# First layer of a four-layer graph network: undivided probabilities, turned reciprocals, scores one round ahead, four stages

## What was changed

In the first layer the exponentials go to the transposes undivided. The reciprocals of one graph's row totals are taken in one instruction, GpSimd repeats each over the 32 columns of its head (`spread`), TensorE turns that into the layout of the product (`turn_shares`), ScalarE copies it out of PSUM (`share`), and VectorE multiplies the product with the values by it on the way out of PSUM (`divided`), in place of ScalarE's copy. The probabilities keep two rounds in place of four. On TensorE the scores of the next round alternate head by head with the transposes of this round, and the first round of the next graph is scored at the end of the step. The output's norm moves into the stage b3, so there are four stages in place of five. GpSimd, not VectorE, applies both norms. The two aggregations of moments are separated from the statistics before them. The diff, cut to the new side of the first layer (the lines taken out stand in the listing above):

```diff
+    def apply_on_pool(self, nc, pool, out, tile, b):
+        pool.wait_ge(self.ready, b.n + 1)
+        for t in range(TILES):
+            last = nc.gpsimd.tensor_scalar(out[:, t * DIM:(t + 1) * DIM], tile(t), self.rstd[:, b.par, t:t + 1],
+                                           self.shift[:, b.par, t:t + 1], ALU.mult, ALU.add)
+        return last
...
+    LAGS = 4
+    ON_ACT = {0: 1, 2: 2, 3: 3}
...
+        low = k.sb("low", [P, 2, HEADS])
+        prob = k.sb("prob", [P, 2, HEADS, NODES])
+        total = k.sb("total", [P, 2, TILES, HEADS])
         rtotal = k.sb("rtotal", [P, TILES, HEADS])
         probT = k.sb("probT", [P, 2, TILES, HEADS, 2 * P])
+        spread = k.sb("spread", [P, TILES, HEADS, HDIM])
+        share = k.sb("share", [P, NODES])
         oT = k.sb("oT", [P, NODES])
         y = k.sb("y", [P, ROW])
...
         @block.gpsimd
...
             def step(found):
+                b0, _, _, b3 = found
+                if b3:
+                    pool.wait_ge(s["rtotal_ready"], b3.n + 1)
+                    if b3.n >= 1:
+                        pool.wait_ge(s["share_psum"], b3.n)
+                    nc.gpsimd.tensor_scalar(spread[:], rtotal[:].unsqueeze(3).broadcast_to([P, TILES, HEADS, HDIM]),
+                                            1.0, 1.0, ALU.mult, ALU.mult).then_inc(s["spread_ready"], 1)
                 if b0:
+                    if b0.n >= 2:
                         pool.wait_ge(s["masked"], b0.n - 1)
                     pool.dma_start(adj[:, b0.par, :].rearrange("p (t m) -> p t m", m=NODES),
                                    dram["adj"][b0.n:b0.n + 1, :, :].rearrange("b (t p) m -> p (b t) m", p=P)
                                    ).then_inc(adj_got[b0.par], 16)
+                    norm.on_pool(nc, pool, b0, s["h_ready"], b0.n)
+                    if b0.n >= 1:
+                        pool.wait_ge(s["hT_psum"], b0.n)
+                    norm.apply_on_pool(nc, pool, h, x_tiles(X, b0), b0).then_inc(s["h_ready"], 1)
                 if b3:
+                    if b3.n == 0:
                         pool.wait_ge(rows_got, 16)
+                    post.on_pool(nc, pool, b3, s["yn_ready"], b3.n)
+                    if b3.n >= 1:
+                        pool.wait_ge(s["yg_ready"], b3.n)
+                    post.apply_on_pool(nc, pool, yn, lambda t: y[:, t * DIM:(t + 1) * DIM], b3
+                                       ).then_inc(s["yn_ready"], 1)
+                    pool.wait_ge(s["yn_ready"], b3.n + 1)
                     nc.gpsimd.tensor_tensor(yg[:], yn[:], gamma, ALU.mult).then_inc(s["yg_ready"], 1)
+                    pool.wait_ge(s["yg_ready"], b3.n + 1)
                     nc.gpsimd.tensor_tensor(yb[:], yg[:], beta, ALU.add).then_inc(s["yb_ready"], 1)
+                    pool.wait_ge(s["yb_ready"], b3.n + 1)
+                    nc.gpsimd.tensor_tensor(x_rows(X, b3), x_rows(X, b3), yb[:], ALU.add
                                             ).then_inc(s["x_updated"], 1)
+            over_steps(pool, step, LAGS)
...
         @block.vector
         def _(dve):
+            def masked_scores(b, nt, hd):
+                if not b:
+                    return
+                g = 4 * b.n + nt
+                if nt == 0 and hd == 0:
+                    dve.wait_ge(s["masked"], b.n + 1)
+                dve.wait_ge(s["score_psum"], 4 * g + hd + 1)
+                if g >= 1:
+                    dve.wait_ge(s["exp_ready"], 4 * (g - 1) + hd + 1)
+                nc.vector.tensor_tensor_reduce(score[:, hd, :], psS[:, hd, :],
+                                               away[:, b.par, nt * NODES:(nt + 1) * NODES], 1.0, FAR,
+                                               ALU.add, ALU.min, low[:, g % 2, hd:hd + 1]).then_inc(s["score_ready"], 1)
+            def evacuate(b, nt, hd):
+                if not b:
+                    return
+                dve.wait_ge(s["probT_psum"], 4 * (4 * b.n + nt) + hd + 1)
+                if b.n >= 1:
+                    dve.wait_ge(s["pv_done"], 2 * (b.n - 1) + nt // 2 + 1)
+                nc.vector.tensor_copy(probT[:, nt // 2, :, hd, (nt % 2) * P:(nt % 2 + 1) * P],
+                                      psT[:, hd % 2, :, :]).then_inc(s["probT_dve"], 1)
...
+            def reciprocals(b):
+                dve.wait_ge(s["exp_ready"], 16 * b.n + 16)
+                if b.n >= 1:
+                    dve.wait_ge(s["spread_ready"], b.n)
+                nc.vector.reciprocal(rtotal[:], total[:, b.par, :, :]).then_inc(s["rtotal_ready"], 1)
+            def divided(b):
+                dve.wait_ge(s["pv_done"], 2 * b.n + 2)
+                dve.wait_ge(s["share_ready"], b.n + 1)
+                if b.n >= 1:
+                    dve.wait_ge(s["proj_psum"], b.n)
+                nc.vector.tensor_tensor(oT[:], psO[:], share[:], ALU.mult).then_inc(s["oT_ready"], 1)
+            def values(b):
+                if b.n == 0:
+                    dve.wait_ge(rows_got, 16)
+                dve.wait_ge(s["v_psum"], b.n + 1)
+                if b.n >= 2:
+                    dve.wait_ge(s["pv_done"], 2 * (b.n - 1))
+                nc.vector.tensor_tensor(V[:, b.par, :], psW[:], bv, ALU.add).then_inc(s["v_ready"], 1)
+            def mask(b):
+                dve.wait_ge(adj_got[b.par], 16 * (b.pair + 1))
+                if b.n >= 2:
+                    dve.wait_ge(s["score_ready"], 16 * (b.n - 1))
+                nc.vector.tensor_scalar(away[:, b.par, :], adj[:, b.par, :], 0.0, BIG, ALU.is_equal,
+                                        ALU.mult).then_inc(s["masked"], 1)
+            def outputs(b):
+                dve.wait_ge(s["proj_psum"], b.n + 1)
+                if b.n >= 1:
+                    dve.wait_ge(s["yn_ready"], b.n)
+                nc.vector.tensor_tensor(y[:], psW[:], bo, ALU.add).then_inc(s["y_ready"], 1)
             def step(found):
+                b0, b1, b2, b3 = found
+                masked_scores(b2, 0, 0)
                 if b0:
                     dve.wait_ge(x_got[b0.par], 16 * (b0.pair + 1))
+                    norm.moments_of(nc, dve, x_tiles(X, b0), b0)
+                masked_scores(b2, 0, 1)
                 if b0:
+                    norm.aggregates(nc, dve, b0)
+                masked_scores(b2, 0, 2)
                 if b3:
+                    reciprocals(b3)
+                masked_scores(b2, 0, 3)
+                evacuate(b2, 0, 1)
+                masked_scores(b2, 1, 0)
+                if b1:
+                    low_half(b1, "q", qhi, qlo, w["bqs"][:, 0:1])
+                masked_scores(b2, 1, 1)
+                masked_scores(b2, 1, 2)
+                if b3:
+                    divided(b3)
+                masked_scores(b2, 1, 3)
+                evacuate(b2, 1, 1)
+                masked_scores(b2, 2, 0)
+                if b1:
+                    low_half(b1, "k", khi, klo, w["bk"][:, 0:1])
+                masked_scores(b2, 2, 1)
+                if b1:
+                    mask(b1)
+                masked_scores(b2, 2, 2)
+                if b1:
+                    values(b1)
+                masked_scores(b2, 2, 3)
+                evacuate(b2, 2, 1)
+                masked_scores(b2, 3, 0)
+                masked_scores(b2, 3, 1)
+                if b3:
+                    outputs(b3)
+                masked_scores(b2, 3, 2)
+                if b3:
+                    dve.wait_ge(s["y_ready"], b3.n + 1)
+                    post.moments_of(nc, dve, lambda t: y[:, t * DIM:(t + 1) * DIM], b3)
+                masked_scores(b2, 3, 3)
+                evacuate(b2, 3, 1)
+                if b3:
+                    post.aggregates(nc, dve, b3)
+            over_steps(dve, step, LAGS)
...
             def exponentials(b, nt, hd):
+                if not b:
+                    return
                 g = 4 * b.n + nt
                 act.wait_ge(s["score_ready"], 4 * g + hd + 1)
+                if g >= 2:
+                    act.wait_ge(s["probT_psum"], 4 * (g - 2) + hd + 1)
+                if nt == 0 and hd == 0 and b.n >= 2:
+                    act.wait_ge(s["rtotal_ready"], b.n - 1)
+                nc.scalar.activation(prob[:, g % 2, hd, :], score[:, hd, :], ACT.Exp, bias=low[:, g % 2, hd:hd + 1],
+                                     scale=-1.0, accum_out=total[:, b.par, nt, hd:hd + 1]).then_inc(s["exp_ready"], 1)
...
+            def rectify(b):
+                act.wait_ge(s["hT_psum"], b.n + 1)
+                if b.n >= 1:
+                    act.wait_ge(s["v_psum"], b.n)
+                nc.scalar.activation(hT[:], psW[:], ACT.Relu).then_inc(s["hT_ready"], 1)
+            def shares(b):
+                act.wait_ge(s["share_psum"], b.n + 1)
+                if b.n >= 1:
+                    act.wait_ge(s["oT_ready"], b.n)
+                nc.scalar.activation(share[:], psW[:], ACT.Copy).then_inc(s["share_ready"], 1)
             def step(found):
...
+                b0, b1, b2, b3 = found
+                evacuate(b3, 3, 2)
+                exponentials(b2, 0, 0)
```

(209 more changed lines are left out.)

159 lines of the change are left out of this document (14 added, 145 removed).

## What the kernel has to compute

```python
q, k, v = (x @ W.T + b).reshape(Bx, Nx, H, D).transpose(0, 2, 1, 3)   # for Wq, Wk, Wv
attn = jnp.einsum('bhnd,bhmd->bhnm', q, k) * scale
attn = jnp.where(adj[:, None, :, :] == 0, NEG, attn)
attn = jax.nn.softmax(attn, axis=-1)
out = jnp.einsum('bhnm,bhmd->bhnd', attn, v)
out = out.transpose(0, 2, 1, 3).reshape(Bx, Nx, C)
out = out @ Wo.T + bo
mu, var = jnp.mean(out, axis=-1, keepdims=True), jnp.var(out, axis=-1, keepdims=True)
return (out - mu) * jax.lax.rsqrt(var + EPS) * gamma + beta
```

## Baseline

| what | before |
|---|---|
| time, median of 3 runs | 1152.71 us (1150.47 to 4391.33) |
| profiled execution: its own time | 1152.19 us |
| profiled execution: span | 1150.4 us |
| granted TensorE clock, mean | 0.925 |
| busy over the span | PE 78%, DVE 77%, ACT 66%, POOL 60% |
| first copy of a product to `att_oT`, and last | 79.7 us, 465.8 us (16 in all) |

### Profiler output for the unedited kernel

How to read it: one execution, slowest core, us unless ns; L and a number is a source line. 1 busy time by engine, 2 the same in 40 slices (tenths; PEclk the granted TensorE clock), 3 DMA queues, 4 the chain that set the end, 5 groups by cost and what they waited for, 6 DMA issues and landing times. The chain is left out here.

```text
span 1150.4 us, 21120 instructions
## 1 busy us (share of the span) xinstructions
PE 892.7 (78%) x6054; PEld 692.6 (60%) x6084; DVE 891.2 (77%) x2636; ACT 763.9 (66%) x1683; POOL 693.0 (60%) x996
## 2 busy tenths in 40 slices
PE   2588888888888888477777749898989898667775
PEld 1365555555555555256666637676777777556665
DVE  2678888888888887478888438889898987679993
ACT  1577777777777778187777437656666654288884
POOL 1346666666666668566565368676767674134543
PEclk9988888889888889689999869999999999789998
DMA  6544334444443420243232022121212120001111
GB/s 150 106 100 96 85 84 90 88 88 90 88 89 84 89 64 10 39 72 56 41 53 37 1 37 38 19 38 19 38 19 38 19 38 1 0 10 38 29 38 37
DMA packets 61506, 62.03 MB, mean 54 GB/s; under 512 B 7632, under 2 KB 48592, under 8 KB 61264
## 3 DMA queue, kind: packets, MB, share of 16 engines
q0 software_dynamic: 25344, 25.17, 15.3%
q1 hardware_dynamic: 36048, 35.52, 12.1%
HBM read 56.46 MB, written 4.19 MB: 53 GB/s over the span
## 5 line engine op out<-in xcount | busy, mean ns | idle before, releaser
L232 POOL TENSOR_SCALAR att_prob<-att_prob,att_rtotal 128x512 f32<-128x512 f32 x256 | 173.6, 696 | 112.1 <-DVE att_rtotal L300 112.1
L394 ACT ACTIVATE att_prob<-att_score,att_low 128x512 f32<-128x512 f32 x256 | 183.7, 720 | 72.7 <-DVE att_low L285 72.7
L285 DVE CUSTOM_DVE_ANT_0 att_score<-att_psS,att_away 128x512 f32<-128x512 f32 x256 | 170.1, 682 | 44.3 <-PE att_psS L479 26.7
L1034 DVE COPY_PREDICATED kinds_chosen<-kinds_is_kind,kinds_psS 128x256 f32<-128x256 uint16 x384 | 135.3, 439 | 37.9 <-PE kinds_psS L1159 36.4
L492 PE MATMUL att_psT<-all_kept,att_prob 128*128 128x128 f32 x1024 | 149.9, 291 | 16.5 <-ACT att_probT L401 14.0
L492 PEld LDWEIGHTS att_psT<-all_kept,att_prob 128*128 128x128 f32 x1024 | 126.7, 150 | 52.4 <-issue 34.5
L401 ACT ACTIVATE att_probT<-att_psT 128x512 f32<-128x512 f32 x192 | 111.2, 587 | 27.8 <-PE att_psO L506 16.3
L1157 PE MATMUL kinds_psS<-kinds_hhi,kinds_ahi 128*128 128x512 f32 x256 | 116.2, 454 | 3.2 <-DVE kinds_not_first L1066 1.7
L479 PE MATMUL att_psS<-att_ks,att_qs 96*128 96x512 f32 x256 | 95.1, 485 | 11.2 <-DMA att_ks<-att_klo 8.6
L1159 PE MATMUL kinds_psS<-kinds_hhi,kinds_alo 128*128 128x512 f32 x256 | 100.8, 394 | 0.0
L1158 PE MATMUL kinds_psS<-kinds_hlo,kinds_ahi 128*128 128x512 f32 x256 | 100.1, 391 | 0.0
(11 more groups left out here) (131 smaller groups left out, 2180.8 us busy)
## 6 DMA issues: line engine op xcount, KB each, us to landing
att_adj<-in_adj POOLq DMA_DIRECT2D x16, 512.0 KB, 5.7
att_qs<-att_qhi SPq DMA_DIRECT2D x128, 64.0 KB, 2.0
att_ks<-att_khi SPq DMA_DIRECT2D x128, 64.0 KB, 2.0
gat_adj<-in_adj POOLq DMA_DIRECT2D x16, 512.0 KB, 5.6
kinds_adj<-in_adj POOLq DMA_DIRECT2D x16, 512.0 KB, 5.6
all_x<-in_x SPq DMA_DIRECT2D x16, 256.0 KB, 3.0
att_qs<-att_qlo SPq DMA_DIRECT2D x64, 64.0 KB, 2.0
att_ks<-att_klo SPq DMA_DIRECT2D x64, 64.0 KB, 2.0
```

The source lines that it names most:

```text
L232: nc.gpsimd.tensor_scalar(pr, pr, rtotal[:, nt, hd:hd + 1], 1.0, ALU.mult, ALU.mult).then_inc(s["prob_ready"], 1)
L285: nc.vector.tensor_tensor_reduce(score[:, hd, :], psS[:, hd, :], away[:, b.par, nt * NODES:(nt + 1) * NODES], 1.0, FAR, ALU.add, ALU.min, ...
L394: nc.scalar.activation(prob[:, nt, hd, :], score[:, hd, :], ACT.Exp, bias=low[:, hd:hd + 1], scale=-1.0, accum_out=total[:, nt, hd:hd + 1] ...
L1034: nc.vector.copy_predicated(chosen[:, t % 2, halves[i]], is_kind[:, kind - 2, cols[i]], psS[:, kind - 1, halves[i]]).then_inc(s["score_tak ...
```

## On the chip

Run time went up by 4.6%.

The kernel became slower: 1203.26 us against 1151.59 us before, a ratio of 1.0463 (95% interval 1.0449 to 1.0476). The ratio compares the fast executions alone, without one of before that took 4391.33 us. Nearly all of the loss lies in the first layer: the second layer's first normalised tile comes at 532.7 us in place of 482.0 us of the profiled executions (spans 1204.4 and 1150.4 us), which is 50.7 of the 54.0 us. Of these 50.7 us the stretch from the first masked score to the last takes 48.1 (38.3 to 503.0 us after, 39.4 to 456.0 us before), the end of the layer behind the last masked score 3.7 (29.7 against 26.0 us), and the beginning gives back 1.1.

The account below looks back on a forecast made before the run. TensorE's wait for y bound the step; afterwards TensorE's 22.5 us floor plus 2 us stalls, about 24.3 us. Savings of 41 us over steps and 6 at the end, 47 in all, give 1105 us (1070 to 1140, 8 in 10).

Parts of the forecast that it names:

- issued a round earlier, with scores of the next step around it: First layer, projection behind y: moving it earlier takes away most of TensorE's 4.4 us a step of waiting.
- TensorE's wait for y: Before nine batches' first transposes TensorE idles 39.6 us, 4.4 us a step, until VectorE has written y; mostly removed.
- the new hand-overs: VectorE's waits for shares, k half and values, and GpSimd's late spread: stalls of 2 us a step over the floor.
- VectorE's share: First-layer step: VectorE loses the norms' applications, 2.6 and 1.1 us, gains a 0.7 us multiplication: about 19.6 us.
- The stated floor of 22.5 us: First-layer step: TensorE gains one more set of four transposes, 1.0 us, on 21.5 us busy.
- GpSimd's spread: After second norm, its application and three 1.3 us passes, GpSimd spreads the next reciprocals 8 to 9 us into the step.
- the strongest way to the other side: GpSimd's chain through spread, turn, share and product sets the step at 27.5 us, kernel 1165 us; no separate chance given.
- One stage less: At the end: one pipeline stage fewer saves about 6 us.
- 17 full steps of 2.4 us: First layer: a step of about 24.3 us instead of 26.7 saves 2.4 us in some 17 full steps, 41 us.

## Afterwards

### Why the prediction was wrong

**The main cause.** The change issues the first scores of a graph in the same step in which its q and k are still being copied, twelve copies each, into the tiles that the scores read. With the order of the change and every copy kept, but with no score waiting for a copy (the scores read the first graph's q and k), the kernel took 1126.84 us in place of 1203.26: the wait costs 76 us, and without it the change would have gained 24 us on the 1150.41 us of the kernel before beside it. With eight of the 24 copies of a graph left out it took 1145.01 us, and with only these scores put back to the start of the next step 1132.44 us, 0.984 of before (0.9823 to 0.9856). With only the output projection moved ahead of the waiting score it still took 1187.64 us, so the place of the projection is not the cause.

**The step that failed.** The prediction counted the projection "issued a round earlier, with scores of the next step around it" as gain: TensorE's wait for y would go, and 2 us a step of stalls were put for the new hand-overs alone. The wait for y did go (39.6 us in nine steps before, none after). But the scores around the projection had a wait of their own, for 24 copies that SyncE issues one after the other, and the prediction has no term for them. Each issue takes about 0.62 us (7.5 us for twelve), and the last lands about 2.0 us after its issue began. Before, a graph's first score stood 5.9 us behind the end of the last issue, where a score that waits stands 1.5 us behind it: about 4.3 us in hand, and as long was the wait for y (4.4 us) that the change was to remove. Moved ahead of the next transposes of h, it closed a loop: score, transposes of h, q, twelve copies, k, twelve copies, score, 30.6 us long by the time lines, and the step came out at 29.6 us on the mean where 24.3 were forecast and 26.7 had been. A wait in an in-order list also holds back all that stands behind it: VectorE stood 6.5 us a step before y, and ScalarE about 6 us before the next transposed probabilities.

**The clock.** After the 4.25 us wait TensorE was granted 0.60 of its clock on the mean from 268.1 to 276.0 us, and the way from the first score to the transposes of h took 7.8 us; in the kernel whose scores wait for no copy the same matmuls took 5.5 us (255.14 to 260.62 us) with the clock whole. So the wait lengthened the loop that it closes. The kernel before paid in this way too: its 4.40 us wait for y was followed by 3.4 us at the lower level (length, busy times by engine, then the clock, 0.50):

```profile
247.60:251.00 3.40, 3.40 (x14) 3.10 (x15) 1.85 (x7) 2.32 (x6) 0.64 (x2) 0.50 0.73 88
```

Over its whole steps it was granted 0.89, and 1.00 where no score waits for a copy. The forecast has no term for the clock in either direction.

**What was right.** VectorE's share: 19.6 us a step were forecast, 18.6 measured; the pass over the mask became 1.2 us shorter, which is in no term (last section), so the terms alone come to 19.8. The new hand-overs and the step without the loop: 24.3 us were forecast, and 24.6 us measured where no score waits for a copy. That closeness is in part luck. The stated floor of 22.5 us and 2 us of stalls make 24.5 and not 24.3, and in that kernel TensorE, at its whole clock, was busy for 21.7 us a step, so that 2.9 us stood over a floor that had been put 0.8 too high. GpSimd's spread: forecast 8 to 9 us into the step, it ended 8.5 us after the second norm's first instruction (244.51 to 253.0 us) and 7.7 us after TensorE began its step (245.30 us), and TensorE waited 1.7 us for it in eight steps. So the strongest way to the other side that was named, GpSimd's chain as the loop of the step with 27.5 us, named a wrong loop; the result lies on its side by another.

**The end of the layer.** One stage less was put at 6 us saved. Measured from the last masked score to the second layer's first normalised tile, the end grew from 26.0 to 29.7 us, and it is 29.6 us in the kernel without the wait. VectorE, after:

```profile
504.55 0.25 DVE L302 RECIPROCAL att_rtotal<-att_total 128x16 f32<-128x16 f32 x1
514.96 0.69 DVE L309 TENSOR_TENSOR att_oT<-att_psO,att_share 128x512 f32<-128x512 f32 x1 [10.16 <-ACT att_share L423]
```

GpSimd's spread between the two:

```profile
512.44 0.62 POOL L240 TENSOR_SCALAR att_spread<-att_rtotal 128x512 f32<-128x512 f32 x1
```

The last graph's reciprocals are ready at 504.8 us, but GpSimd spreads them only behind the norm of the graph ahead, so the product waits 10.2 us. The end came out 3.7 us longer in place of 6 us shorter; this wait is the likely reason, and no run took it away alone. The end too kept the kernel without the wait (1126.84 us) above the 1105 us forecast: its scores' stretch shrank by 27.4 us (416.6 to 389.2 us), not by 41. That is 13 times the 2.1 us that its step lost (26.7 to 24.6), where 17 full steps of 2.4 us had been counted.

### What to carry to other kernels

Before an operation is issued earlier, look up when its last operand really lands, copies and their issue times included, and lay that moment against the new place in the list; here 4.3 us were in hand, about as long as the wait that was to be removed. Follow the moved operation round to itself: if it now stands ahead of what starts its own operands' production, the chain through queues and copies becomes the shortest possible step, and engines that look lighter only wait more. Where a table says "issue" for a long wait that recurs once a step, read the DMA queue's time line beside the engine's.

### What the runs showed of the hardware

Small copies are paid in the issuing queue. The 64 KB copies between SBUF tiles took SyncE about 0.62 us each to issue, twelve in 7.5 us, and the 256 KB load of x took 0.58 us, so that here the issue did not grow with the bytes. The copies of k landed 2.0 us after their issue at the median, those of q 3.5 us. The Trainium skill's page "DMA: Bandwidth & Descriptors", section "Issuing engines are not separate DMA queues", says that the time to initiate a DMA is usually small relative to the DMA itself; here one issue was about 0.3 of the 2.0 us, and 24 of them in a row made 15.8 us of a 30.6 us loop.

VectorE's pass over the mask (128x2048 bf16, SBUF to SBUF), which the diff only moves to another place, fell from 1844 to 688 ns at the median. Before, one such pass from 245.01 to 246.86 us ran beside GpSimd's addition into x (245.03, 1.27 us); after, one at 289.75 us ran when GpSimd was idle. In the kernel before alone, the twelve passes that ran beside this addition took 1.84 to 1.85 us, and the first three, which found GpSimd idle, 0.68 to 0.69, as this one (GpSimd idle from 81.31 to 83.41 us):

```profile
82.42 0.69 DVE L367 TENSOR_SCALAR att_away<-att_adj 128x2048 bf16<-128x2048 bf16 x1
```

All passes of this line, before and then after (ns minimum, median, maximum):

```profile
L367 DVE TENSOR_SCALAR att_away<-att_adj x16: 684/1844/1850, 28.6 to 433.6; 128x2048 bf16<-128x2048 bf16 x16
```

```profile
L323 DVE TENSOR_SCALAR att_away<-att_adj x16: 682/688/692, 25.0 to 467.5; 128x2048 bf16<-128x2048 bf16 x16
```

The Trainium skill's page "SBUF — State Buffer", section "SBUF: two separate sides", says that VectorE, in some of its modes, and GpSimd take a shared pair of ports for a whole instruction, so that one blocks the other. The trace agrees in size: 1.85 us is about GpSimd's 1.27 us and the pass's own 0.69 us, less their overlap. The passes go by GpSimd's work within one kernel; no run changed that alone. The pass became 1.2 us shorter a step, which is in no term of the forecast.
